# Cross attention on eight cores: the mask's transfer on SP, TensorE's order anew, and the last three half queries as fp32r products

## The chip, the cores and the metric

The program runs on the 8 cores of one Trainium2 chip. Each core takes 256 of the 2048 query rows and shares nothing with the others. The metric is the device time of the slowest core, in microseconds (us). Engines are TensorE (PE; PEld is its weight load), VectorE (DVE), ScalarE (ACT), GpSimd (POOL) and SyncE (SP, which here only issues transfers).

## What is computed

Grouped-query cross attention with residual and layer norm: 32 query heads share 8 key and value heads of width 16, and there are 64 context rows.

```python
q = hidden_state @ Wq + bq
k = encoder_hidden_state @ Wk + bk
v = encoder_hidden_state @ Wv + bv
scores = jnp.einsum('bkgld,bksd->bkgls', q, k) * scale
scores = scores + encoder_attention_mask[:, :, None, :, :]
attn = jax.nn.softmax(scores, axis=-1)
out = jnp.einsum('bkgls,bksd->bkgld', attn, v)
out = out.transpose(0, 3, 1, 2, 4).reshape(b, l, H)
out = out @ Wo + bo
x = out + hidden_state
return (x - mu) * jax.lax.rsqrt(var + EPS) * gamma + beta
```

## The kernel before

Each engine's instructions are written out by hand in the order in which it runs them, with semaphores between engines; nothing is scheduled by a tool.

The 512 query channels are four chunks c of 128 (8 heads each). For a chunk, `queries(c)` multiplies four 128x128 weight tiles k with the transposed input (128x256), in float32: TensorE runs each such product as two instructions, so a chunk shows as 8 in the trace and a half chunk as 4. ACT adds the bias (`add_queries`). `scores(c)` multiplies with a block-diagonal key matrix into two PSUM banks that ACT has filled with the mask (`place_mask`). DVE takes maxima over 32 columns (`peaks`), splits each into three bfloat16 parts and transposes them (`max_parts`, whose last step writes `max_rows`). `shift(c)` subtracts these on TensorE, ACT takes `exps(c)`, and `outputs(c)` multiplies with the values, whose 17th column gives the sum of weights; that takes 32 small instructions for a chunk. DVE divides (`invert_sums`, `divide`), `turn_outputs(c)` transposes, and `project(c)` multiplies with `wo`. For chunks 0 to 2 the projection is already made of three fp32r products, high by high, high by low and low by high: ACT rounds to fp32r (`o_high`, `wo_high`), and DVE and POOL subtract for the low parts (`o_low`, `wo_low`). The last chunk is projected in float32. The 256 rows are two tiles t of 128; `project(c, (t,))` is one of them. DVE then makes the layer norm tile by tile, and SP stores.

At the start, SP issues all inputs in one queue, `ctx_wk` first, except for the mask, which ACT's queue issues at the same moment. TensorE opens six PSUM banks with products of zeros (bfloat16, 128x512), spreads the mask over four groups with one product, and computes `keys()` once `ctx_wk` has landed. `keep_busy(n)` runs n more products of zeros that add nothing. `repeat_keys()` waits for DVE's bias add of the keys.

Where buffers are shared: queries 0 and 2 use bank `ps_w`, queries 1 `ps_y`, and queries 3 `ps_o`, which must first be free of the values (`v_ready`, ACT's four copies in `value_blocks`). `scores(2)` waits for the mask that ACT puts back into the bank after `exps(0)`.

Of the kernel before, what the change touches and what calls it, by code (L numbers as in the profile page):

```python
# [16 lines left out]
ALU = mybir.AluOpType  # L17
# [6 lines left out]
P = 128  # L24
# [29 lines left out]
def cross_attention(nc, mask_s, wq_x_top, x_low, ctx_wk, wv, wq, wo, x_n, bo, gamma_beta, out):  # L54
    with ExitStack() as ctx:
# [18 lines left out]
        x_top_sb = wq_x_top_sb[:, NK * P:].rearrange("p (k n) -> p k n", k=NK // 2)  # L74
        wq_first = wq_x_top_sb[:, 0:NK * P].rearrange("p (k n) -> p k n", k=NK)
        ones = sb("ones", [P, D])
        mask_pick = sb("mask_pick", [P, P])
# [44 lines left out]
        ctx_in = sem("ctx_in")  # L122
        wv_in = sem("wv_in")
        wq_in = [sem(f"wq_in{c}") for c in range(1, NC)]
        wo_in = [sem(f"wo_in{h}") for h in range(2)]
# [81 lines left out]
        @block.sync  # L207
        def _(sp):
            sp.dma_start(ctx_wk_raw[:], ctx_wk).then_inc(ctx_in, 16)
            sp.dma_start(wq_x_top_sb[:], wq_x_top).then_inc(x_top_in, 16)  # L210
            sp.dma_start(x_low_sb[:], x_low).then_inc(x_low_in, 16)
            sp.dma_start(wq_sb[:, 0], wq[0]).then_inc(wq_in[0], 16)
            sp.dma_start(wv_sb[:], wv).then_inc(wv_in, 16)
            for c in range(2, NC):
# [18 lines left out]
        def _(pe):  # L233
# [43 lines left out]
            def queries(c, ks=range(NK)):  # L277
                if c == 0:
                    pe.wait_ge(mask_kept, 1)
                    pe.wait_ge(x_top_in, 16)  # L280
                else:
                    pe.wait_ge(wq_in[c - 1], 16)
                weights = wq_first if c == 0 else wq_sb[:, c - 1]
                if c == 2:

                    pe.wait_ge(queries_added, 1)
                if c == 3:

                    pe.wait_ge(v_ready, GRP)
                for k in ks:  # L290
                    if c == 0 and k == NK // 2:
                        pe.wait_ge(x_low_in, 16)
                    last = mm(query_bank(c)[:, 0:T], weights[:, k, :], x_rows(k), start=k == 0 and c != 1, stop=k == NK - 1,  # L293
                              skip_group_check=True)
                if k == NK - 1:
                    last.then_inc(queries_done, 1)
# [87 lines left out]
            spread_mask()  # L384
            keep_busy(1, ps_y[:, 0, :])
            keys()
            keep_busy(1, ps_y[:, 0, :])
            repeat_keys()
            keep_busy(1, ps_y[:, 0, :])
            queries(0)  # L390
            queries(1, (0, 1))
            scores(0)
            queries(1, (2, 3))
            values()
            queries(2, (0, 1))
            turn_values()
            scores(1)
# [4 lines left out]
            scores(2)  # L402
            outputs(0)
            scores(3)
            shift(2)
            outputs(1)
            turn_outputs(0)
            outputs(2)
            shift(3)
            project(0)  # L410
            turn_outputs(1)
            turn_outputs(2)
            for t in range(NT):
                outputs(3, tiles=(t,))
            project(1, (0,))
            turn_outputs(3, (0,))
            project(2, (0,))
# [7 lines left out]
        def _(act):  # L425
# [6 lines left out]
            def value_blocks():  # L432
                act.wait_ge(v_done, 1)
                for g in range(GRP):
                    go(v_blk[:, :, :, g, 0:HD].rearrange("p k h d -> p h k d"), ps_o[:, 0:2 * P].rearrange("p (h k d) -> p h k d", h=2, k=KVH),
                       ACT.Copy, scale=early_sb[:, E_VHEAD + g:E_VHEAD + g + 1]).then_inc(v_ready, 1)

            def exps(c):
# [27 lines left out]

            act.dma_start(mask_s_sb[0:HALF, :], mask_s).then_inc(mask_in, 16)
            act.wait_ge(eps_set, 1)
# [8 lines left out]
            for q in range(QPC):  # L477
# [7 lines left out]
               ps_o[:, 0:S].rearrange("p (h o s) -> p h o s", h=2, o=1).broadcast_to([P, 2, GRP, HALF]),  # L485
               ACT.Identity, bias=early_sb[:, E_BV:E_BV + 1]).then_inc(vt_repeated, 1)
            add_queries(1)
            value_blocks()
            exps(0)
# [4 lines left out]
            place_mask(3)  # L494
            wo_high(0)
            act.wait_ge(y_opened, NT)
            place(0)
            exps(2)
            o_high(0)

            act.wait_ge(k_ready, NC)
            place(1)
            wo_high(1)
            wo_high(2)
            exps(3)
# [6 lines left out]
        def _(dve):  # L512
# [65 lines left out]
            for c in range(NC):  # L578
                key_block(c)
            dve.wait_ge(zeroed, 1)  # L580
            for c in range(2):
# [9 lines left out]
            for c in range(1, NC - 1):  # L591
                invert_sums(c)
                divide(c)
            o_low(1)
            o_low(2)
            for t in range(NT):
                tile = slice(t, t + 1)
                invert_sums(3, tile)
                divide(3, tile)

# [33 lines left out]
        def _(pool):  # L634
# [17 lines left out]
            def add_bias(t):  # L652
                gp.tensor_tensor(res[:, t, :], res[:, t, :], bo_sb[:], ALU.add).then_inc(res_ready, 1)  # L653

            pool.wait_ge(res_in, 16)
            pool.wait_ge(bo_in, 16)
# [79 lines left out]
```

## Time and profile before

| | us |
|---|---|
| median of 3 runs | 43.77 (43.72 to 43.79) |
| profiled execution | 44.19 |
| span of its slowest core, core 0 | 42.5 |
| outside that span | 1.7 |
| spans of the eight cores | 39.8 to 42.5 |
| PE busy on core 0 | 33.6 |
| DVE busy on core 0 | 21.3 |
| ACT busy on core 0 | 18.8 |
| POOL busy on core 0 | 9.4 |

The profile is of core 0. Its span is 2.7 us longer than that of core 4, although both run the same instructions, so the rows of the slowest core are to be read beside those of a fast one. TensorE's busy time is modelled from overlapping instructions; the time from one start to the next tells more.

### The profile page before, as it was taken

To read this page: it belongs to the slowest core of one execution; us is meant where nothing else is said; L and a number is where in the kernel's file an instruction comes from. 1 tells how busy PE (TensorE), PEld (TensorE's weight loads), DVE (VectorE), ACT (ScalarE), POOL (GpSimd) and SP (SyncE) were. 2 spreads that over 40 slices of the span, in tenths; PEclk is the share of its full clock that TensorE was granted. 3 is DMA by queue.
4 is the path that set the end of the run, shared out by engine and by line. 5 is a ranking of instruction groups with operands and counts; after the bars stand their busy time and mean duration, and the time that the engine had idled before them with its cause. 6 is when DMAs were issued, how large, how long until landed. Compare 5 with 4: busy or idle time off the path is not lost.

```text
span 42.5 us, 788 instructions; the slowest of 8 cores (39.8 to 42.5 us)
## 1 busy us (share of the span) xinstructions
PE 33.6 (79%) x291; PEld 22.4 (53%) x291; DVE 21.3 (50%) x59; ACT 18.8 (44%) x40; POOL 9.4 (22%) x16
## 2 busy tenths in 40 slices
PE   1994830999999999999999988999999999900000
PEld 1220300858886668758846844797788748100000
DVE  1870000024900399069602989999439119998800
ACT  0850069940022007699979964589860201000000
POOL 2570000200000000000199208304990000505000
PEclk9999999555999999999999999999999999999995
DMA  0079959998998996982000000000000000006061
GB/s 0 6 123 362 254 212 265 257 228 324 374 378 174 185 152 224 417 359 96 0 0 15 0 0 0 0 15 0 0 0 8 0 0 0 0 0 247 0 214 33
DMA packets 2211, 5.23 MB, mean 123 GB/s; under 512 B 256, under 2 KB 512, under 8 KB 2208
## 3 DMA queue, kind: packets, MB, share of 16 engines
q1 hardware_dynamic: 2160, 5.12, 41.6%
q10 hardware_dynamic: 48, 0.07, 1.0%
q8 instruction: 2, 0.03, 0.3%
q14 instruction: 1, 0.01, 0.1%
HBM read 4.66 MB, written 0.52 MB: 122 GB/s over the span
## 4 chain that ended last, share of the span: by engine, by line
PE 59%; DVE 16%; DMA 15%; issue 1%; DVEq 1%
DMA ctx_wk_raw<-ctx_wk 15%; PE ps_w L293 9%; PE ps_s L305 8%; PE ps_s L317 5%; PE ps_y L293 5%; PE ps_o L293 4%; PE ps_s L340 4%; DVE stats L603 3%; DVE centred L612 3%; DVE half_max L527 3%; DVE y L620 3%; PE ps_y L250 3%; PE ps_y L366 3%; PE ps_o L241 3%; PE ps_w L340 3%; PE ps_y L371 3%
## 5 line engine op out<-in xcount | busy, mean ns | idle before, releaser
L527 DVE TRANSPOSE_TENSOR_REDUCE half_max<-ps_s 128x16 f32<-128x512 f32 x8 | 5.2, 694 | 6.5 <-PE ps_s L305 6.5
L653 POOL TENSOR_TENSOR res<-res,bo_sb 128x512 f32<-128x512 f32 x2 | 2.5, 1266 | 13.5 <-DVE max_rows L562 13.5
L639 POOL TENSOR_TENSOR wo_lo<-wo_raw,wo_hi 128x512 fp32r<-128x512 f32 x3 | 3.8, 1277 | 4.4 <-ACT wo_hi L464 2.4
L441 ACT ACTIVATE probs<-ps_s 128x512 f32<-128x512 f32 x8 | 4.3, 597 | 0.9 <-PE ps_s L317 0.9
L305 PE MATMUL ps_s<-queries_t,k_blk 64*128 64x256 f32 x32 | 4.5, 401 | 0.0
L460 ACT ACTIVATE ps_s<-mask_sb 128x512 f32<-128x512 f32 x8 | 4.4, 604 | 0.1
L305 PEld LDWEIGHTS ps_s<-queries_t,k_blk 64*128 64x128 f32 x32 | 2.8, 186 | 1.2 <-issue 1.1
L371 PE MATMUL ps_y<-zeros 128*128 128x512 bf16 x5 | 2.6, 567 | 0.9 <-POOL zeros L641 0.9
L577 DVE TENSOR_SCALAR kt<-ps_o,ctx_wk_raw 128x64 f32<-128x64 f32 x1 | 0.3, 284 | 5.4 <-PE ps_o L241 5.4
L366 PE MATMUL ps_y<-wo_hi,o_hi 128*128 128x512 f32 x6 | 2.8, 463 | 0.0
L317 PE MATMUL ps_s<-max_rows,neg_pick 128*128 128x512 bf16 x8 | 2.4, 384 | 0.3 <-DVE max_rows L562 0.3
L430 ACT ACTIVATE queries_t<-ps_w,ctx_wk_raw 128x256 f32<-128x256 f32 x2 | 1.0, 488 | 3.5 <-PE ps_w L293 3.5
L671 POOL TENSOR_TENSOR rstd<-var_eps,neg_half 128x1 f32<-128x1 f32 x2 | 1.1, 560 | 6.2 <-DVE var_eps L609 6.2
L241 PE MATMUL ps_o<-ctx_wk_raw 128*64 128x64 f32 x16 | 1.1, 321 | 1.6 <-DMA ctx_wk_raw<-ctx_wk 1.6
L367 PE MATMUL ps_y<-wo_lo,o_hi 128*128 128x512 f32 x6 | 2.4, 398 | 0.0
L368 PE MATMUL ps_y<-wo_hi,o_lo 128*128 128x512 f32 x6 | 2.4, 392 | 0.0
L603 DVE BATCH_NORM_STATS2 stats<-ps_y 128x6 f32<-128x512 f32 x2 | 1.4, 696 | 1.8 <-PE ps_y L362 1.8
L241 PEld LDWEIGHTS ps_o<-ctx_wk_raw 128*64 128x64 f32 x16 | 0.9, 221 | 2.3 <-DMA ctx_wk_raw<-ctx_wk 2.3
L518 DVE TENSOR_TENSOR k_blk<-ps_y,ctx_wk_raw 128x256 f32<-128x256 f32 x4 | 1.4, 417 | 1.3 <-PE ps_y L250 1.3
L362 PE MATMUL ps_y<-wo_raw,o_last 128*128 128x512 f32 x4 | 2.0, 591 | 0.0
L371 PE MATMUL ps_s<-zeros 128*128 128x512 bf16 x4 | 1.9, 635 | 0.0
L484 ACT ACTIVATE vt_rep<-ps_o,ctx_wk_raw 128x256 f32<-128x256 f32 x1 | 0.5, 473 | 3.1 <-PE ps_o L266 3.1
(88 smaller groups left out, 63.6 us busy)
## 6 DMA issues: line engine op xcount, KB each, us to landing
wo_raw<-wo SPq DMA_DIRECT2D x2, 512.0 KB, 12.4
wq_sb<-wq SPq DMA_DIRECT2D x3, 256.0 KB, 8.8
wq_x_top_sb<-wq_x_top SPq DMA_DIRECT2D x1, 512.0 KB, 7.3
res<-x_n SPq DMA_DIRECT2D x1, 512.0 KB, 9.6
gamma_beta_sb<-gamma_beta SPq DMA_DIRECT2D x1, 512.0 KB, 13.1
ctx_wk_raw<-ctx_wk SPq DMA_DIRECT2D x1, 392.0 KB, 6.5
x_low_sb<-x_low SPq DMA_DIRECT2D x1, 256.0 KB, 7.5
wv_sb<-wv SPq DMA_DIRECT2D x1, 256.0 KB, 8.6
```

The source lines that it names most:

```text
L241: last = mm(ps_o[side, 0:S], ctx_wk_sb[:, k, S + side.start:S + side.stop], ctx_wk_sb[:, k, 0:S], start=k == 0, stop=k == NK - 1)
L293: last = mm(query_bank(c)[:, 0:T], weights[:, k, :], x_rows(k), start=k == 0 and c != 1, stop=k == NK - 1, skip_group_check=True)
L305: last = mm(ps_s[:, c % 2, q, half * T:(half + 1) * T], k_blk[r, c, half, :], queries_t[r, c, :], start=False, stop=half == 1, skip_group_ ...
L317: mm(ps_s[:, c % 2, q, :].rearrange("p (h n) -> p h n", h=2), neg_pick[:, q, :], rows, start=False, stop=True, skip_group_check=True).then ...
L340: last = mm(bank[side, at:at + GRP * VW], probs[:, c, q, half, t * P + side.start:t * P + side.stop], v_blk[:, QPC * c + q, half].rearrang ...
L366: mm(ps_y[:, t, :], oh, wo_hi[:, c, :], start=False, stop=False, skip_group_check=True)
L371: return mm(bank, zeros[:, 0:1].broadcast_to([P, P]), zeros[:, 0:1].broadcast_to([P, D]), start=True, stop=True, skip_group_check=True)
L441: go(probs[:, c, q].rearrange("p h n -> p (h n)"), ps_s[:, c % 2, q, :], ACT.Exp).then_inc(exp_done, 1)
L460: go(ps_s[:, c % 2, q, :], mask_sb[:], ACT.Copy).then_inc(mask_placed, 1)
L527: v.tensor_reduce(half_max[:, q], ps_s[:, c % 2, q, :].rearrange("p (h n r) -> p h n r", h=2, r=BLK), AX.X, ALU.max, apply_transpose=True) ...
L603: v.bn_stats(stats[:, t, :], ps_y[:, t, :]).then_inc(stats_done, 1)
L639: gp.tensor_tensor(wo_lo[:, c, :], wo_raw[:, c, :], wo_hi[:, c, :].bitcast(F32), ALU.subtract).then_inc(wo_lo_ready, 1)
```

## The change

Four things change.

The mask's transfer goes from ACT's queue to the head of SP's, so `ctx_wk` and all behind it are issued one transfer later; `wv` and the second weight chunk of the queries change places.

TensorE's order changes. There are three products of zeros between mask and keys in place of one, and none ahead of `queries(0)`. `values()` comes straight after `queries(0)`, `queries(1)` is no longer cut in two, the first half of `outputs(1)` goes ahead of `scores(3)`, and the end of the program is interleaved otherwise.

The second half of `queries(2)` (k = 2 and 3) and all of `queries(3)` become three fp32r products for each k. DVE rounds the input (`x_hi`, two casts of 128x512 between the key blocks and the first maxima), ACT rounds the weights (`wq_hi`), and POOL subtracts (`x_lo`, `wq_lo`).

On ACT and DVE the copies around `wo`, `place` and `o_low` are put into another order.

```diff
 sync:
+            sp.dma_start(mask_s_sb[0:HALF, :], mask_s).then_inc(mask_in, 16)
             sp.dma_start(ctx_wk_raw[:], ctx_wk).then_inc(ctx_in, 16)
             sp.dma_start(wq_x_top_sb[:], wq_x_top).then_inc(x_top_in, 16)
             sp.dma_start(x_low_sb[:], x_low).then_inc(x_low_in, 16)
+            sp.dma_start(wv_sb[:], wv).then_inc(wv_in, 16)
             sp.dma_start(wq_sb[:, 0], wq[0]).then_inc(wq_in[0], 16)
-            sp.dma_start(wv_sb[:], wv).then_inc(wv_in, 16)
 tensor, queries(c, ks):
+                if c == 3 or c == 2 and ks[0] > 0:
+                    pe.wait_ge(x_hi_ready, 2)
+                    pe.wait_ge(x_lo_ready, 2)
+                    pe.wait_ge(wq_hi_ready, c - 1)
+                    pe.wait_ge(wq_lo_ready, c - 1)
+                    for k in ks:
+                        wh, wl, xh, xl = wq_hi[:, c - 2, k, :], wq_lo[:, c - 2, k, :], x_hi[:, k, :], x_lo[:, k, :]
+                        mm(query_bank(c)[:, 0:T], wh, xh, start=c == 3 and k == 0, stop=False, skip_group_check=True)
+                        mm(query_bank(c)[:, 0:T], wh, xl, start=False, stop=False, skip_group_check=True)
+                        last = mm(query_bank(c)[:, 0:T], wl, xh, start=False, stop=k == NK - 1, skip_group_check=True)
+                    if k == NK - 1:
+                        last.then_inc(queries_done, 1)
+                    return
 tensor, the order:
             spread_mask()
-            keep_busy(1, ps_y[:, 0, :])
+            keep_busy(3, ps_y[:, 0, :])
             keys()
             keep_busy(1, ps_y[:, 0, :])
             repeat_keys()
-            keep_busy(1, ps_y[:, 0, :])
             queries(0)
-            queries(1, (0, 1))
+            values()
             scores(0)
-            queries(1, (2, 3))
-            values()
+            queries(1)
+            turn_values()
             queries(2, (0, 1))
-            turn_values()
             scores(1)
 ...
             outputs(0)
+            outputs(1, (0,))
             scores(3)
             shift(2)
-            outputs(1)
+            outputs(1, (1,))
             turn_outputs(0)
             outputs(2)
             shift(3)
-            project(0)
+            project(0, (0,))
             turn_outputs(1)
+            project(0, (1,))
             turn_outputs(2)
-            for t in range(NT):
-                outputs(3, tiles=(t,))
+            outputs(3, tiles=(0,))
             project(1, (0,))
+            outputs(3, tiles=(1,))
             turn_outputs(3, (0,))
 scalar:
+            def wq_high(c):
+                act.wait_ge(wq_in[c - 1], 16)
+                ks = slice(NK // 2 if c == 2 else 0, NK)
+                go(wq_hi[:, c - 2, ks], wq_sb[:, c - 1, ks], ACT.Copy).then_inc(wq_hi_ready, 1)
 ...
-            act.dma_start(mask_s_sb[0:HALF, :], mask_s).then_inc(mask_in, 16)
 ...
+            wq_high(2)
             add_queries(1)
+            wq_high(3)
             value_blocks()
 ...
-            wo_high(0)
             act.wait_ge(y_opened, NT)
             place(0)
+            wo_high(0)
             exps(2)
+            wo_high(1)
             o_high(0)
+            wo_high(2)
 
             act.wait_ge(k_ready, NC)
             place(1)
-            wo_high(1)
-            wo_high(2)
             exps(3)
 vector:
+            for h, landed in ((0, x_top_in), (1, x_low_in)):
+                dve.wait_ge(landed, 16)
+                v.tensor_copy(x_hi[:, h * NK // 2:(h + 1) * NK // 2, :], (x_top_sb, x_low_sb)[h][:]).then_inc(x_hi_ready, 1)
             dve.wait_ge(zeroed, 1)
 ...
             o_low(1)
+            invert_sums(3, slice(0, 1))
+            divide(3, slice(0, 1))
             o_low(2)
-            for t in range(NT):
-                tile = slice(t, t + 1)
-                invert_sums(3, tile)
-                divide(3, tile)
+            invert_sums(3, slice(1, 2))
+            divide(3, slice(1, 2))
 gpsimd:
+            for h in range(2):
+                pool.wait_ge(x_hi_ready, h + 1)
+                ks = slice(h * NK // 2, (h + 1) * NK // 2)
+                gp.tensor_tensor(x_lo[:, ks], (x_top_sb, x_low_sb)[h][:], x_hi[:, ks].bitcast(F32), ALU.subtract).then_inc(x_lo_ready, 1)
+            for c in (2, 3):
+                pool.wait_ge(wq_hi_ready, c - 1)
+                ks = slice(NK // 2 if c == 2 else 0, NK)
+                gp.tensor_tensor(wq_lo[:, c - 2, ks], wq_sb[:, c - 1, ks], wq_hi[:, c - 2, ks].bitcast(F32), ALU.subtract).then_inc(wq_lo_ready, 1)
             pool.wait_ge(res_in, 16)
```

TensorE from the mask's product to the first scores, before (L257 is `spread_mask`, L371 the zeros, L241 `keys`, L250 `repeat_keys`, L293 `queries`, L305 `scores`):

```order
L257 MATMUL ps_w<-mask_s_sb,mask_pick 128x512 [waits mask_pick_ready,mask_rest_zeroed,mask_in]
L371 MATMUL ps_y<-zeros 128x512
L241 MATMUL ps_o<-ctx_wk_raw 64x64 [waits ctx_in]
...
L371 MATMUL ps_y<-zeros 128x512
L250 MATMUL ps_y<-kt,pick 64x64 [waits kt_added,y_opened,pick_ready]
...
L371 MATMUL ps_y<-zeros 128x512
L293 MATMUL ps_w<-wq_x_top_sb 128x256 [waits x_top_in,mask_kept]
```

And the same place after the change (L266, L393, L250, L259, L315 in the same roles; L275 is `values`, L327 `scores`):

```order
L266 MATMUL ps_w<-mask_s_sb,mask_pick 128x512 [waits mask_pick_ready,mask_rest_zeroed,mask_in]
L393 MATMUL ps_y<-zeros 128x512 x3
L250 MATMUL ps_o<-ctx_wk_raw 64x64 [waits ctx_in]
...
L259 MATMUL ps_y<-kt,pick 64x64 x7
L315 MATMUL ps_w<-wq_x_top_sb 128x256 [waits x_top_in,mask_kept]
...
L275 MATMUL ps_o<-ctx_wk_raw,wv_sb 64x64 [waits kt_added,wv_in]
L275 MATMUL ps_o<-ctx_wk_raw,wv_sb 64x64 x7
L327 MATMUL ps_s<-queries_t,k_blk 128x256 [waits mask_placed,queries_added,k_ready]
```

Two products of zeros have moved in ahead of the keys, the one ahead of the queries is gone, and the values stand ahead of the first scores.

TensorE from `shift(0)` to `shift(1)`, before (L317 is `shift`):

```order
L317 MATMUL ps_s<-max_rows,neg_pick 128x512 [waits max_ready,neg_pick_ready]
L317 MATMUL ps_s<-max_rows,neg_pick 128x512
L293 MATMUL ps_w<-x_low_sb,wq_sb 128x256 [waits queries_added,wq_in2]
L293 MATMUL ps_w<-x_low_sb,wq_sb 128x256
L293 MATMUL ps_o<-wq_x_top_sb,wq_sb 128x256 [waits v_ready,wq_in3]
L293 MATMUL ps_o<-wq_x_top_sb,wq_sb 128x256
L293 MATMUL ps_o<-x_low_sb,wq_sb 128x256 x2
L317 MATMUL ps_s<-max_rows,neg_pick 128x512 [waits max_ready]
```

And after (L306 to L308 are the three products, L339 `shift`):

```order
L339 MATMUL ps_s<-max_rows,neg_pick 128x512
L306 MATMUL ps_w<-x_hi,wq_hi 128x256 [waits x_lo_ready,wq_hi_ready,x_hi_ready,wq_lo_ready,queries_added,wq_in2]
L307 MATMUL ps_w<-x_lo,wq_hi 128x256
L308 MATMUL ps_w<-x_hi,wq_lo 128x256
...
L306 MATMUL ps_o<-x_hi,wq_hi 128x256 [waits x_lo_ready,wq_hi_ready,x_hi_ready,wq_lo_ready,v_ready,wq_in3]
L307 MATMUL ps_o<-x_lo,wq_hi 128x256
L308 MATMUL ps_o<-x_hi,wq_lo 128x256
...
L339 MATMUL ps_s<-max_rows,neg_pick 128x512 [waits max_ready]
```

Six float32 products (twelve instructions in the trace) have become eighteen of fp32r, which also wait for DVE, ACT and POOL.

ACT from its first bias add to the first exponentials after the change (L452 is `add_queries`, L463 `wq_high`, L457 `value_blocks`, L468 `exps`):

```order
L452 ACTIVATE queries_t<-ps_w,ctx_wk_raw 128x256
L510 ACTIVATE vt_rep<-ps_o,ctx_wk_raw 128x256
L463 ACTIVATE wq_hi<-wq_sb 128x256
L452 ACTIVATE queries_t<-ps_y,ctx_wk_raw 128x256
L463 ACTIVATE wq_hi<-wq_sb 128x512
L457 ACTIVATE v_blk<-ps_o,ctx_wk_raw 128x2x8x16 x4
L468 ACTIVATE probs<-ps_s 128x512 x2
```

The two roundings of the weights stand ahead of the second bias add and of the value blocks; before, nothing stood there.

## Rows read from the trace of the kernel before

**Rows 1.** The page: TensorE's granted clock, core 0, 40 slices of the span.
```profile
PEclk9999999555999999999999999999999999999995
```

**Rows 2.** Spans and granted clocks of the cores.
```profile
core 0: 42.5 us, clock 0.948
...
core 4: 39.8 us, clock 0.998
```

**Rows 3.** PE in order of time, core 4: start us, us, what.
```profile
5.84 0.69 PE L241 MATMUL ps_o<-ctx_wk_raw 128*64 128x64 f32 x16
...
7.92 1.03 PE L293 MATMUL ps_w<-wq_x_top_sb 128*128 128x256 f32 x4
```

**Rows 4.** The same of core 0; in brackets, the idle time before.
```profile
4.39 1.13 PE L257 MATMUL ps_w<-mask_s_sb,mask_pick 128*128 128x512 f32 x2 [0.70 <-DMA mask_s_sb<-mask_s]
...
7.35 1.12 PE L241 MATMUL ps_o<-ctx_wk_raw 128*64 128x64 f32 x16 [1.62 <-DMA ctx_wk_raw<-ctx_wk]
...
10.48 1.15 PE L293 MATMUL ps_w<-wq_x_top_sb 128*128 128x256 f32 x4
```

**Rows 5.** Stretches of core 0: bounds, length, busy us by engine, granted clock, DMA.
```profile
3.90:7.30 3.40, 1.34 (x3) 0.40 (x3) 0.00 (x0) 1.65 (x3) 0.00 (x0) 1.00 1.03 260
7.30:10.70 3.40, 3.33 (x35) 2.54 (x36) 0.80 (x3) 1.72 (x5) 0.30 (x1) 0.50 0.97 269
```

**Rows 6.** The chain of waits, core 0: start us, us, what.
```profile
18.44 0.54 PE ps_s L317 x2
18.98 0.86 PE ps_w L293 x4
19.84 1.73 PE ps_o L293 x8
21.56 0.43 PE ps_s L317 x2
22.00 1.11 PE ps_s L305 x8
...
28.78 0.54 PE ps_s L317 x2
```

**Rows 7.** SP in order of time, core 0.
```profile
0.80 0.38 SPq L209 DMA_DIRECT2D ctx_wk_raw<-ctx_wk  x1
1.23 0.42 SPq L210 DMA_DIRECT2D wq_x_top_sb<-wq_x_top  x1
```

**Rows 8.** PE in order of time, core 1.
```profile
10.69 1.13 PE L293 MATMUL ps_y<-wq_x_top_sb,wq_sb 128*128 128x256 f32 x4 [0.96 <-DMA wq_sb<-wq]
```

**Rows 9.** The chain of waits, core 0: an fp32r product, and two transposes.
```profile
29.55 0.24 PE ps_y L367
...
30.71 0.22 PE ps_w L349 x2
```

**Rows 10.** DVE in order of time, core 0.
```profile
16.54 0.45 DVE L562 STREAM_TRANSPOSE max_rows<-max_cols 128x256 bf16<-128x256 bf16 x1
...
20.49 0.45 DVE L562 STREAM_TRANSPOSE max_rows<-max_cols 128x256 bf16<-128x256 bf16 x1
23.09 1.31 DVE L527 TRANSPOSE_TENSOR_REDUCE half_max<-ps_s 128x16 f32<-128x512 f32 x2 [2.15 <-PE ps_s L305]
...
28.15 0.45 DVE L562 STREAM_TRANSPOSE max_rows<-max_cols 128x256 bf16<-128x256 bf16 x1
```

**Rows 11.** Instructions by line and shape, core 0: count, busy us, mean ns.
```profile
L639 POOL TENSOR_TENSOR wo_lo<-wo_raw,wo_hi 128x512 fp32r<-128x512 f32 x3 | 3.8, 1277 | 4.4 <-ACT wo_hi L464 2.4 <-DVE max_rows L562 2.0
L464 ACT ACTIVATE wo_hi<-wo_raw 128x512 fp32r<-128x512 f32 x3 | 1.8, 626 | 0.0
```

**Rows 12.** ACT in order of time, core 0: the value blocks.
```profile
17.41 1.58 ACT L435 ACTIVATE v_blk<-ps_o,ctx_wk_raw 128x256 f32<-128x256 f32 x4 [0.43 <-PE ps_o L274]
```

**Rows 13.** The chain of waits, core 0: outputs(3), tile 0 and tile 1.
```profile
31.15 0.62 PE ps_o L340 x16
31.77 0.47 PE ps_s L340 x16
```

More of the change, by code:

```diff
@@ L75, in cross_attention @@
         wq_first = wq_x_top_sb[:, 0:NK * P].rearrange("p (k n) -> p k n", k=NK)
+        x_hi = sb("x_hi", [P, NK, T], F32R)
+        x_lo = sb("x_lo", [P, NK, T], F32R)
+        wq_hi = sb("wq_hi", [P, 2, NK, P], F32R)
+        wq_lo = sb("wq_lo", [P, 2, NK, P], F32R)
         ones = sb("ones", [P, D])
@@ L123, in cross_attention @@
         wv_in = sem("wv_in")
+        x_hi_ready = sem("x_hi_ready")
+        x_lo_ready = sem("x_lo_ready")
+        wq_hi_ready = sem("wq_hi_ready")
+        wq_lo_ready = sem("wq_lo_ready")
         wq_in = [sem(f"wq_in{c}") for c in range(1, NC)]
```

## The prediction, made before the changed kernel had run

> **What bounds the kernel now.** I read the page's line of granted clocks first: the reader is to see a hole of three slices near the start and full clock after it [rows 1]. The list of cores comes next: core 0, which sets the time, spans 42.5 us and core 4 39.8, on the same instructions [rows 2]. So 2.7 us of the slowest core's time are no work that the program demands. Where they arise, TensorE in order of time tells. On core 4 the keys begin at 5.84 and the first query product at 7.92, 2.08 later [rows 3]; on core 0 at 7.35 and 10.48, 3.13 later [rows 4]. From the first query product to the end of the span core 4 needs 39.8 - 7.92 = 31.9 us and core 0 42.5 - 10.48 = 32.0. All the difference between cores is therefore made before the queries: 1.5 us by when `ctx_wk` lands, and 1.05 by the clock. The stretches of core 0 show what came ahead of that: from 3.9 to 7.3 TensorE was granted 2.4 GHz and was busy for 1.34 of 3.40 us, with 0.70 of waiting for the mask and 1.62 for `ctx_wk` [rows 4]; in the next 3.4 us it was granted 1.2 GHz [rows 5].
>
> After that the chain of waits is TensorE nearly all the way to the last product, then DVE's layer norm. Time taken from TensorE between the queries and the projection is time saved as long as DVE's maxima don't come late. I call that part the body.
>
> **The start, on the slowest core.** Three terms.
> The mask no longer shares the queues with `ctx_wk`, and TensorE's opening zeros last until the mask is there, so the 0.70 us go; three products of zeros follow in place of one. For a core whose clock is not yet raised, this means TensorE is busy without a gap when it matters. If the hole goes, keys to queries take 2.08 in place of 3.13: **-1.05**.
> The product of zeros ahead of `queries(0)` is gone. Two products of that shape take 0.43 in a shift [rows 6], so one is **-0.22**.
> `ctx_wk` is issued 0.43 later, one transfer's distance on SP [rows 7]. It is between 0 (if the data lands by bandwidth, since the mask's bytes moved then anyway) and 0.43 late; I take the middle, rounded up, **+0.25**. The two added zeros cost 2 x 0.22 only on cores where `ctx_wk` has landed; the slowest waited 1.62 us for it, which covers them. A core like core 4 does pay them, and has 2.7 us to spare.
> Sum of the start: **-1.02**; bounds -1.27 and, if the hole stays, about +0.03.
>
> The swap of `wv` and the queries' weights has a floor of its own. Core 1 waited until 10.69 for the transfer that is fourth in SP's queue [rows 8]. Now `wv` stands there and is needed 1.73 (eight query instructions [rows 6]) after the first query product. If it lands on such a core at 10.9, the queries could as well have begun at 9.2, and the core ends at 9.2 + 31.9 less the body's gain. Core 0 would begin at 10.48 - 1.02 = 9.46. The stall stays just under the slowest core, but no faster start than about 9.2 pays.
>
> **The fp32r products.** Before, twelve instructions from `shift(0)` to `shift(1)` take 0.86 + 1.73 = 2.59 us, 0.216 each [rows 6]. Now there are 18. The nearest rows are an fp32r product of 512 columns, 0.24 (six in a row average 0.23), and a transpose of 128 columns with a 128x128 float32 weight load, 0.11 [rows 9]. With 256 columns a product streams half as much as the first, which gives 0.12, and the second gives 0.11 as the least that a load of that size lets through. I take 0.12: 18 x 0.12 = 2.16, **-0.43**. Bounds: 0.11 gives -0.61; 0.23, if the stream saves nothing, gives 18 x 0.23 = 4.14, +1.55.
>
> The row of the transposes could also be read as a load that nothing hides. The Trainium skill, "TensorE: Matmul & The Clock Gate", has that rule: under "LDWEIGHTS (loading the stationary operand)" a load of P columns takes P / 1.2 ns, and under "The mechanism" it overlaps running products only where the row group differs. By it, as an estimate, each product would cost 107 for the load and 107 for the stream. The 512-column rows speak against it here: 0.24 [rows 9] leaves next to nothing for an unhidden load.
>
> DVE limits what this can give. From the end of `scores(1)` (18.44, where `shift(0)` begins) to the end of DVE's transpose (20.49 + 0.45) [rows 10] it is 2.50; `shift(0)` and the new products take 0.54 + 2.16 = 2.70. So the gain stands, and at 0.11 each would run into DVE after 0.6.
>
> The helpers' work lies beside. DVE's two casts of 128x512 come between the key blocks and the first maxima; at the 0.65 us that a reduction of that size takes (two are 1.31 [rows 10]) they need 1.3 us, in a gap of about 1.8 until the first scores, and `max_rows` of chunk 0 is ready at 16.99 with its shift at 18.44 [rows 6, 10], 1.45 to spare. POOL needs 1.28 for 128x512 [rows 11]: x 3.5 = 4.5 us. Only the last 1.28 hangs on `wq_high(3)`, which ends some 1.6 us before the second half of `queries(2)`, and `queries(3)` comes 0.7 later still: about 1 us to spare. On ACT 0.63 [rows 11] and 0.4 stand ahead of the value blocks (1.58 [rows 12]); these now follow `turn_values()`, which comes a query half and 1.06 of scores before `shift(0)`, so the exponentials start within 0.1 of where they did. If that cover went, `add_queries(2)` would hold `scores(2)` by as much. I cost all this at nothing.
>
> **The rest of the order.** Up to `scores(1)` the same pieces run in another order, with one cut of a query fewer. A change between tile shapes costs 0.15 at the end of the kernel (0.62 against 0.47 for equal work [rows 13]); I take **-0.1**.
> The first half of `outputs(1)` fills the 0.3 us that TensorE waits for chunk 2's maxima. But DVE is busy without a gap from 23.09 to 28.60 [rows 10], so `shift(3)`, now at 28.78 [rows 6], can't begin before 28.65: **-0.13**, not -0.3.
> At the end the same pieces are interleaved more finely, and `outputs(3)` of tile 1 now stands between two projections: two more changes of shape at 0.15, **+0.3** on the way to tile 0's last product. Bounds: 0 and +0.4.
>
> Body: -0.43 - 0.1 - 0.13 + 0.3 = **-0.36**. With the start: 44.19 - 1.02 - 0.36 = 42.81 for the profiled execution. The median of 43.77 lies 0.42 below that; its slowest core must have lost less at the start, so less can be won back there. I take 0.2 off the gain: 43.77 - 1.18 = 42.6. The bound of about 42.4 from the late `wv` (9.2 + 31.9 - 0.36 + 1.7) lies close below.
>
> **Rivals.**
> *The hole stays on the slowest core.* For it: a core that already has full clock now ends mask and zeros earlier than `ctx_wk` lands, and then idles up to 2 us, where 2.1 us of idling in 3.4 came before the fall [rows 5]. Against it: more zeros, and it needs a core where both the raised clock comes early and `ctx_wk` late. Then keys to queries save only a product of zeros at 1.2 GHz and 0.25 is lost: start about -0.13. Sum 44.19 - 0.13 - 0.36 = 43.7 in a run like the profiled, some 43.4 as a median. Chance 0.22.
> *The weight load is not hidden.* If the load and the stream of every fp32r product add up, 0.11 + 0.11, the 18 take 18 x 0.215 = 3.87, +1.28 in place of -0.43. Body +1.35, with the start +0.33 on 44.19, so 44.3 after the same 0.2: slower. It decides from 0.195 us a product, where the 1.0 gained elsewhere is used up. It is the result of the skill's rule above, in this kernel's rows. Against it is the 0.24 for 512 columns. Chance 0.08.
> *More than forecast.* Products at 0.11, no cost at the end, `ctx_wk` not late: body -0.83, start -1.27, less the same 0.2: 43.77 - 1.9 = 41.9. The late `wv` must then land earlier too. Chance 0.15.
>
> **How the numbers follow.** Forecast 42.6, chance 0.55; the rivals 0.22 at 43.4, 0.15 at 41.9, 0.08 at 44.3. The range from 41.9 to 43.6 takes in all but the slower rival and the edges, 0.8 or a little more. 0.2% is 0.09 us, about what a measurement of this kernel can tell from no change. Faster by more: forecast, the better case, and nearly all of the first rival, 0.87. Within: 0.04, where the hole stays and the products give half. Slower: 0.09.
>
> **What would show it.** Start: no slice at half clock between the keys and the queries on the slowest core, and the spans of the cores closer together; wrong if the line still has its hole or `ctx_wk` lands over 0.4 later. Products: lines L306 to L308 start 0.12 apart and `shift(1)` begins 2.7 after `shift(0)`; at 0.2 or more the forecast falls. DVE's casts end before the first scores, and TensorE waits at L306 for neither POOL nor ACT; a wait there for `wq_lo` would break the cover. `shift(3)` waits for `max_rows`. From `shift(3)` to tile 0's last product it takes 0.3 more than before; if less, the forecast is too high.

## The result and the profile after

| | before | after |
|---|---|---|
| median | 43.78 us (4 runs) | 42.25 us (4 runs, 42.04 to 43.26) |
| ratio | | 0.964, 95% interval 0.958 to 0.969 |
| profiled execution | 44.19 us | 42.11 us |
| span of its slowest core | 42.5 us | 40.4 us |

The change makes the kernel faster by 3.6%. Some executions of either kernel come out slower than the rest; the ratios here leave those out, the medians do not.

The page, with the granted clock and its header, of the changed kernel:

```profile
span 40.4 us, 815 instructions; the slowest of 8 cores (39.5 to 40.4 us)
...
PE 33.3 (82%) x298; PEld 21.7 (54%) x298; DVE 22.1 (55%) x61; ACT 19.9 (49%) x42; POOL 13.9 (35%) x20
...
PEclk9999999999999999999999999999999999999999
```

The hole of [rows 1] is gone, and the cores now lie within 0.9 us of one another where they lay 2.7 apart [rows 2]. TensorE is busy for 0.3 us less in all.

TensorE in order of time, core 0 after, start and duration first, the idle time before in brackets (L266 the mask's product, L393 zeros, L250 keys, L315 queries, L275 values):

```profile
3.48 1.91 PE L266 MATMUL ps_w<-mask_s_sb,mask_pick 128*128 128x512 f32 x2
5.18 1.38 PE L393 MATMUL ps_y<-zeros 128*128 128x512 bf16 x3
6.49 0.69 PE L250 MATMUL ps_o<-ctx_wk_raw 128*64 128x64 f32 x16
...
8.35 1.13 PE L315 MATMUL ps_w<-wq_x_top_sb 128*128 128x256 f32 x4
...
10.70 0.69 PE L275 MATMUL ps_o<-ctx_wk_raw,wv_sb 128*64 128x64 f32 x16 [0.36 <-DMA wv_sb<-wv]
```

Beside [rows 4] this shows most of the gain. The mask is there when TensorE reaches it, at 3.48, and there is no idle time up to the keys; these take 0.69 in place of 1.12, and the first query product comes at 8.35 in place of 10.48, 2.1 us earlier. Then TensorE waits 0.36 for `wv`, the wait that the prediction's floor had named. The keys' start at 6.49 is set by the mask and three zeros now, no longer by `ctx_wk`.

The two transfers, core 0, from issue to landing in us (the last number), at first before and then after:

```profile
ctx_wk_raw<-ctx_wk SPq DMA_DIRECT2D x1, 392.0 KB, 6.5
mask_s_sb<-mask_s ACTq DMA_DIRECT2D x1, 64.0 KB, 3.6
```

```profile
ctx_wk_raw<-ctx_wk SPq DMA_DIRECT2D x1, 392.0 KB, 3.7
mask_s_sb<-mask_s SPq DMA_DIRECT2D x1, 64.0 KB, 1.8
```

The mask needs 1.8 to 1.9 on every core after, and needed 2.9 to 4.1 before. `ctx_wk` needed 3.4 to 6.5 before, and core 0 had the 6.5; after it is 3.3 to 4.2. So in this profile the quickest cores are as they were, and the late ones are gone.

The chain of waits after, core 0, from `shift(0)` to the last product of tile 0 (L339 is `shift`, L327 `scores`, L306 to L308 the three products, L384 the last projection):

```profile
16.52 0.54 PE ps_s L339 x2
17.06 0.12 PE ps_w L306
17.18 0.12 PE ps_w L307
17.30 0.12 PE ps_w L308
...
19.21 0.48 PE ps_s L339 x2
19.69 1.11 PE ps_s L327 x8
...
26.35 0.60 PE ps_s L339 x2
...
31.91 0.87 PE ps_y L384 x2
```

The eighteen products stand 0.12 apart. From `shift(0)` to the end of `scores(2)` it takes 20.80 - 16.52 = 4.28, where [rows 6] have 23.11 - 18.44 = 4.67, 0.39 more.

What the helpers cost stands in the rows of DVE and POOL after, core 0, in order of time (L610 the casts, L555 the maxima, L689 and L693 the subtractions):

```profile
9.79 0.42 DVE L610 CAST x_hi<-wq_x_top_sb 128x512 fp32r<-128x512 f32 x1
10.12 0.42 DVE L610 CAST x_hi<-x_low_sb 128x512 fp32r<-128x512 f32 x1
12.55 1.31 DVE L555 TRANSPOSE_TENSOR_REDUCE half_max<-ps_s 128x16 f32<-128x512 f32 x2 [2.01 <-PE ps_s L327]
```

```profile
12.87 0.72 POOL L693 TENSOR_TENSOR wq_lo<-wq_sb,wq_hi 128x256 fp32r<-128x256 f32 x1
15.48 1.26 POOL L693 TENSOR_TENSOR wq_lo<-wq_sb,wq_hi 128x512 fp32r<-128x512 f32 x1 [1.90 <-ACT wq_hi L463]
```

DVE idles 2.0 us behind its casts, and POOL's last subtraction ends at 16.74, 0.9 us before `queries(3)`, which needs it, begins at 17.61. Nothing of this is on the path.

A measure that helps from here on is the time from the first query product to the end of the span, core by core. Where no transfer is waited for behind the first query product, it is nearly the same on every core of a profile: 31.9 before (core 4: 39.8 - 7.92), 31.7 after (core 3: 40.2 - 8.46). Single cores of other profiles are up to 0.3 above that. So the body gave 0.2 us, and the start the rest.

### The profile page after: what moved, and what is told of

It is laid out like the page before. It is cut to its first block, busy times and chain, and to the rows that moved or that the text cites. A ratio compares the mean times of both kernels' runs of the same rounds, so it can differ in the third digit from the quotient of the medians.

```text
span 40.4 us, 815 instructions; the slowest of 8 cores (39.5 to 40.4 us)
## 1 busy us (share of the span) xinstructions
PE 33.3 (82%) x298; PEld 21.7 (54%) x298; DVE 22.1 (55%) x61; ACT 19.9 (49%) x42; POOL 13.9 (35%) x20
## 4 chain that ended last, share of the span: by engine, by line
PE 41%; DVE 23%; DMA 20%; SPq 4%; issue 3%; DVEq 1%
DMA wv_sb<-wv 20%; PE ps_s L327 8%; DVE half_max L555 6%; PE ps_y L315 5%; PE ps_s L339 4%; DVE stats L634 3%; DVE centred L643 3%; DVE y L651 3%; PE ps_y L388 3%; PE ps_y L390 2%; PE ps_y L389 2%; PE ps_y L384 2%; PE ps_w L315 2%; PE ps_o L275 2%; PE ps_o L362 2%
## 5 line engine op out<-in xcount | busy, mean ns | idle before, releaser
L555 DVE TRANSPOSE_TENSOR_REDUCE half_max<-ps_s 128x16 f32<-128x512 f32 x8 | 5.2, 693 | 5.3 <-PE ps_s L327 5.3
L468 ACT ACTIVATE probs<-ps_s 128x512 f32<-128x512 f32 x8 | 4.3, 598 | 1.1 <-PE ps_s L339 1.0
L327 PE MATMUL ps_s<-queries_t,k_blk 64*128 64x256 f32 x32 | 4.5, 402 | 0.0
L393 PE MATMUL ps_y<-zeros 128*128 128x512 bf16 x6 | 2.8, 570 | 0.9 <-POOL zeros L672 0.9
L327 PEld LDWEIGHTS ps_s<-queries_t,k_blk 64*128 64x128 f32 x32 | 2.8, 186 | 1.1 <-issue 0.8
L689 POOL TENSOR_TENSOR x_lo<-wq_x_top_sb,x_hi 128x512 fp32r<-128x512 f32 x1 | 1.4, 1377 | 5.0 <-DVE x_hi L610 5.0
L339 PE MATMUL ps_s<-max_rows,neg_pick 128*128 128x512 bf16 x8 | 2.4, 384 | 0.3 <-DVE max_rows L590 0.3
L693 POOL TENSOR_TENSOR wq_lo<-wq_sb,wq_hi 128x256 fp32r<-128x256 f32 (+1 forms) x2 | 2.0, 991 | 1.9 <-ACT wq_hi L463 1.9
L497 ACT ACTIVATE mask_sb<-ps_w 128x512 f32<-128x512 f32 x1 | 0.6, 597 | 3.1 <-PE ps_w L266 3.1
L384 PE MATMUL ps_y<-wo_raw,o_last 128*128 128x512 f32 x4 | 2.0, 591 | 0.0
L393 PEld LDWEIGHTS ps_y<-zeros 128*128 128x128 bf16 x6 | 0.7, 127 | 2.5 <-issue 1.5
L491 ACT ACTIVATE wo_hi<-wo_raw 128x512 fp32r<-128x512 f32 x3 | 1.9, 640 | 0.0
L393 PE MATMUL ps_s<-zeros 128*128 128x512 bf16 x4 | 1.9, 634 | 0.0
```

Source lines behind the costliest of these rows:

```text
L327: last = mm(ps_s[:, c % 2, q, half * T:(half + 1) * T], k_blk[r, c, half, :], queries_t[r, c, :], start=False, stop=half == 1, skip_group_ ...
L339: mm(ps_s[:, c % 2, q, :].rearrange("p (h n) -> p h n", h=2), neg_pick[:, q, :], rows, start=False, stop=True, skip_group_check=True).then ...
L384: mm(ps_y[:, t, :], o_last[:, t * P:(t + 1) * P], wo_raw[:, c, :], start=False, stop=True, skip_group_check=True).then_inc(y_done, 1)
L393: return mm(bank, zeros[:, 0:1].broadcast_to([P, P]), zeros[:, 0:1].broadcast_to([P, D]), start=True, stop=True, skip_group_check=True)
L468: go(probs[:, c, q].rearrange("p h n -> p (h n)"), ps_s[:, c % 2, q, :], ACT.Exp).then_inc(exp_done, 1)
L555: v.tensor_reduce(half_max[:, q], ps_s[:, c % 2, q, :].rearrange("p (h n r) -> p h n r", h=2, r=BLK), AX.X, ALU.max, apply_transpose=True) ...
```

## The experiments

**The mask at SP's head alone.**

```diff
 sync, before:
+            sp.dma_start(mask_s_sb[0:HALF, :], mask_s).then_inc(mask_in, 16)
             sp.dma_start(ctx_wk_raw[:], ctx_wk).then_inc(ctx_in, 16)
 scalar:
-            act.dma_start(mask_s_sb[0:HALF, :], mask_s).then_inc(mask_in, 16)
```

> The kernel before with the mask's transfer moved to the head of SP's queue, and nothing else changed. Theory (the mask as a transfer of its own on ACT's queue is what spread the landing of ctx_wk, 4.2 to 7.3 us, over the cores): ctx_wk lands by about 5.3 on every core, TensorE has no wait for the mask, and no core starts the queries later than about 8.6; the time falls by 1.2 to 1.8 us, to about 42.3. Rival (the late landing was chance of one execution, and the gain of the change is from more zeros holding the clock): ctx_wk still lands at 6.5 to 7.5 on some cores and the time falls by less than 0.5 us.

42.50 us as a median, 0.968 of before, interval 0.960 to 0.977; spans 39.8 to 40.6. One line gives nearly the whole gain. The slowest core's start, TensorE in order of time (L258 the mask's product, L242 keys, L294 queries):

```profile
3.48 1.92 PE L258 MATMUL ps_w<-mask_s_sb,mask_pick 128*128 128x512 f32 x2
5.19 0.63 PE L372 MATMUL ps_y<-zeros 128*128 128x512 bf16 x1
5.75 0.96 PE L242 MATMUL ps_o<-ctx_wk_raw 128*64 128x64 f32 x16
...
8.11 1.03 PE L294 MATMUL ps_w<-wq_x_top_sb 128*128 128x256 f32 x4
```

No core waits for the mask or starts its queries after 8.25, where before four of eight started after 9.3. `ctx_wk` needs 3.2 to 4.1 from issue to landing here.

**The changed kernel with the mask back on ACT's queue.**

```diff
 sync, after:
-            sp.dma_start(mask_s_sb[0:HALF, :], mask_s).then_inc(mask_in, 16)
 scalar:
+            act.dma_start(mask_s_sb[0:HALF, :], mask_s).then_inc(mask_in, 16)
```

> The changed kernel with the mask's transfer back on ACT's queue. Theory: the spread of landings returns (ctx_wk at over 6 us on some cores) and the time rises by about 1 us, to 43.2; three products of zeros may soften it. Rival (zeros and order carry the gain): no more than 0.3 us slower than the changed kernel, about 42.4.

44.13 us, 1.012 of before, interval 1.008 to 1.015: without the first line of the change all the rest makes the kernel slower. That is more than the theory asked for. TensorE on the slowest core, 7:

```profile
4.79 2.07 PE L265 MATMUL ps_w<-mask_s_sb,mask_pick 128*128 128x512 f32 x2 [1.10 <-DMA mask_s_sb<-mask_s]
6.65 1.49 PE L392 MATMUL ps_y<-zeros 128*128 128x512 bf16 x3
8.07 1.12 PE L249 MATMUL ps_o<-ctx_wk_raw 128*64 128x64 f32 x16
...
10.50 1.13 PE L314 MATMUL ps_w<-wq_x_top_sb 128*128 128x256 f32 x4
```

TensorE idles 1.10 ahead of the mask and then runs at half pace to the end of the keys: the mask's product takes 2.07 (1.08 to 1.13 at full pace), the zeros 1.49, the keys 1.12. The pace is read from these durations. The granted clock of this core reads 1.00 from 3.7 to 10.1; only on core 0 before do the profile's rows show 0.50 beside keys of 1.12 [rows 4, 5]. That these cores too run at 1.2 GHz is inferred from the equal durations. As far as the rows show, they didn't fall to that pace but began with it: on every core of the changed kernel the opening zeros are 0.43 apart (four from 1.77 to 3.48), and two products of that shape in a shift take 0.43 together. Here this pace lasts longer. The three zeros cost double in it, and `ctx_wk` isn't waited for at all. Cores 1, 3 and 4 show the same after 0.9 of idling and end at 41.9 to 42.0; core 2, which waited for nothing, ends at 39.0. From the queries on, all need 31.7 to 31.8.

The kernel before has the same on three cores besides core 0. Core 3, in order of time:

```profile
4.92 2.08 PE L257 MATMUL ps_w<-mask_s_sb,mask_pick 128*128 128x512 f32 x2 [1.23 <-DMA mask_s_sb<-mask_s]
...
7.35 1.12 PE L241 MATMUL ps_o<-ctx_wk_raw 128*64 128x64 f32 x16
```

Cores 5 and 7 show it after 0.62 and 0.52 of idling. But idling doesn't always bring it: core 6 waited 0.78 for the mask and had full pace in the product behind (1.12), as had core 0 after its 0.70 [rows 4].

**TensorE kept busy, the mask still late.** The kernel before with three zeros more ahead of the mask's product.

```diff
 tensor, before:
+            keep_busy(3, ps_y[:, 0, :])
             spread_mask()
             keep_busy(1, ps_y[:, 0, :])
```

> The kernel before, mask still on ACT's queue, with three more products of zeros ahead of the mask's product, so that TensorE has no idle time while the mask's transfer lands at 3.7 to 4.9. It tells apart what of the early mask counts. Theory (the gap ahead of the mask keeps TensorE's clock at 1.2 GHz for long after, on the slowest cores): no core computes its keys at 1.2 GHz for more than a fraction, and the time falls by 0.7 to 1.2 us although the mask is no earlier. Rival (what counts is that the mask and ctx_wk land earlier): 0.3 us or less, or slower, since 1.3 us of zeros at 1.2 GHz stand ahead of the mask.

43.21 against 44.10 us, 0.982, interval 0.974 to 0.990, about 0.8 us. TensorE on core 7 and on the slowest core, 0:

```profile
4.76 1.27 PE L257 MATMUL ps_w<-mask_s_sb,mask_pick 128*128 128x512 f32 x2
5.86 0.38 PE L371 MATMUL ps_y<-zeros 128*128 128x512 bf16 x1
6.17 0.69 PE L241 MATMUL ps_o<-ctx_wk_raw 128*64 128x64 f32 x16
```

```profile
6.98 0.69 PE L241 MATMUL ps_o<-ctx_wk_raw 128*64 128x64 f32 x16 [1.43 <-DMA ctx_wk_raw<-ctx_wk]
...
9.41 1.10 PE L293 MATMUL ps_w<-wq_x_top_sb 128*128 128x256 f32 x4 [0.18 <-DMA wq_x_top_sb<-wq_x_top]
```

The keys take 0.69 on all eight cores. So roughly half of the gain (0.8 of the 1.4 us that the mask's move gives alone; the interval allows 0.5 to 1.2) comes from closing the gap, though the mask is as late as before; the remainder goes with the early mask, by subtraction. Core 0 idles for 1.43 us behind the mask's product and the zero and keeps its clock here, granted full in all slices, where it fell before after 0.70 and 1.62 of idling [rows 4].

**Float32 products again**, and no casts or subtractions, at first by themselves, then with the changed kernel beside them.

```diff
 tensor, after:
-                if c == 3 or c == 2 and ks[0] > 0:
+                if False:
 scalar, and likewise the casts of vector and the subtractions of gpsimd:
-            wq_high(2)
...
-            wq_high(3)
```

> The changed kernel with the last three half queries as float32 products again, and without the casts and subtractions on DVE, ACT and POOL. Theory (18 products at 0.12 in place of 12 instructions at 0.216, nothing given back): 0.4 us slower than the changed kernel, from shift(0) to shift(1) 3.1 us in place of 2.7. Rival (DVE's casts, ACT's roundings or POOL's subtractions cost something elsewhere): less than 0.2 us slower, or no difference.

> The changed kernel with float32 products in the last three half queries and no splitting on the other engines, timed again with the changed kernel beside it. Theory: 0.4 us above the changed kernel (12 x 0.216 in place of 18 x 0.12). Rival (part of the 0.4 is given back at the next wait for DVE, or was taken by the helpers): 0.2 us or less.

First 43.05 us, 0.973 of before, interval 0.963 to 0.983. Then 42.88 us, 0.981, interval 0.975 to 0.988, beside the changed kernel's

> The changed kernel itself, so that the next three have it beside them on the same chip. Both theories: 0.96 to 0.97 of the kernel before, as at first.

42.43 us, 0.969, interval 0.963 to 0.976. The medians differ by 0.45. The chain of waits of the second run, core 1:

```profile
17.02 0.54 PE ps_s L339 x2
17.56 0.86 PE ps_w L315 x4
18.42 1.73 PE ps_o L315 x8
20.15 0.43 PE ps_s L339 x2
...
32.80 0.87 PE ps_y L384 x2
```

`shift(0)` to `shift(1)` is 3.13, and 2.69 after: 0.44. To tile 0's last projection it is 32.80 - 17.02 = 15.78, and 31.91 - 16.52 = 15.39 after: 0.39. So 0.05 is given back, and no more.

**Half products.** Each product of 256 columns cut into two of 128, so that the weights are loaded twice as often.

```diff
 tensor, after:
+                        for n in range(2):
+                            cols = slice(n * P, (n + 1) * P)
-                        mm(query_bank(c)[:, 0:T], wh, xh, start=c == 3 and k == 0, stop=False, skip_group_check=True)
+                            mm(query_bank(c)[:, cols], wh, xh[:, cols], start=c == 3 and k == 0 and n == 0, stop=False, skip_group_check=True)
...
```

> The changed kernel with each fp32r product of 256 columns cut into two of 128, same data, twice the weight loads. It measures the load by itself. Theory (loads run beside the products, and a product's distance is the longer of load and stream): 0.107 to 0.11 from one start to the next, as for the transposes, so shift(0) to shift(1) grows from 2.6 to about 4.3. Rival (a load of fp32r weights takes no longer than the stream of 128 columns): 0.06 each and no growth.

44.65 us in its one execution. TensorE in order of time, from the second product to the last:

```profile
17.70 0.27 PE L309 MATMUL ps_w<-x_lo,wq_hi 128*128 128x128 f32 x1
...
21.50 0.28 PE L310 MATMUL ps_o<-x_hi,wq_lo 128*128 128x128 f32 x1
21.61 0.61 PE L341 MATMUL ps_s<-max_rows,neg_pick 128*128 128x512 bf16 x2
```

35 steps take 21.61 - 17.70 = 3.91, 0.112 each. Half the columns cost 0.112 and the whole 0.12, so something other than the number of columns sets the pace at 128. The theory says that it is the load. A stream of fp32r that runs at half pace below 256 columns would give the same, and no run tells the two apart. That the load lies beside the stream at 256 doesn't hang on it: the fp32r products of 512 columns in the changed kernel's projection stand 0.233 apart (three from 26.96 to 27.66 in its chain). The 256 columns more cost 0.113, so of the 0.12 hardly 0.01 is left for anything but the columns.

**The end's order of before.**

```diff
 tensor, after:
-            outputs(3, tiles=(0,))
+            for t in range(NT):
+                outputs(3, tiles=(t,))
             project(1, (0,))
-            outputs(3, tiles=(1,))
```

> The changed kernel with both tiles of outputs(3) together again ahead of project(1, tile 0). Theory (each change of tile shape on TensorE costs about 0.15 us on the way to tile 0's last product): 0.25 to 0.3 us faster than the changed kernel, about 41.95, with tile 0's last product 6.1 us after shift(3) in place of 6.4. Rival (the finer interleaving covers a wait for o_low(1) or wo_low(1)): no faster, and TensorE idles ahead of project(1).

> The changed kernel with both tiles of outputs(3) together again ahead of project(1, tile 0), timed again with the changed kernel beside it. Theory (two changes of tile shape saved, 0.15 each): 0.25 to 0.3 us below the changed kernel. Rival (what was seen at first, 0.23, was the spread of the executions): within 0.1 us of it.

42.02 us, 0.957 of before, interval 0.947 to 0.967; and again 41.95, 0.962, interval 0.956 to 0.968, beside 0.969 of the changed kernel. The intervals overlap, the traces don't. The chain of the second run:

```profile
26.79 0.61 PE ps_s L339 x2
...
32.04 0.87 PE ps_y L384 x2
```

`shift(3)` to the start of tile 0's last product is 5.25 here and 5.56 after (26.35 to 31.91): 0.31. TensorE doesn't idle in this stretch in either. Queries to end is 31.4 on the cores without waits, against 31.7. By its medians this is the fastest version found.

**The old order of the first queries**, with the weights ahead of `wv` on SP.

```diff
 sync, after:
+            sp.dma_start(wq_sb[:, 0], wq[0]).then_inc(wq_in[0], 16)
             sp.dma_start(wv_sb[:], wv).then_inc(wv_in, 16)
-            sp.dma_start(wq_sb[:, 0], wq[0]).then_inc(wq_in[0], 16)
 tensor, after:
             queries(0)
-            values()
+            queries(1, (0, 1))
             scores(0)
-            queries(1)
-            turn_values()
+            queries(1, (2, 3))
+            values()
             queries(2, (0, 1))
+            turn_values()
             scores(1)
```

> The changed kernel with the order of before from queries(0) to scores(1) (first query chunk, half of the second, scores, other half, values) and with the second weight chunk ahead of wv on SP again. Theory (the place of wv in the queue is the floor: the changed kernel's TensorE waits up to 0.4 us for wv on its slowest core, and would wait as long for the weight chunk that now stands there): no change, within 0.15 us. Rival (values straight after the first chunk saves a cut, 0.1, and the fifth place in the queue suits the weights better): 0.2 to 0.4 us slower.

43.33 us, 0.982, interval 0.975 to 0.990, some 0.5 above the changed kernel's 0.969, whose interval ends at 0.976: my theory was wrong and the rival right. The profiled execution took 44.53 us, the longest of the six, so the wait on its slowest core is the price at its worst:

```profile
12.53 1.13 PE L315 MATMUL ps_y<-wq_x_top_sb,wq_sb 128*128 128x256 f32 x4 [1.55 <-DMA wq_sb<-wq]
```

In the changed kernel 0.6 us of values and 1.1 of scores stand between the first chunk and the need for these weights, and only `wv` is wanted at once. What such waits cost in a usual execution isn't shown. The steadier part is the rest: queries to end is 32.0 to 32.2 on the cores without waits, 0.3 above the changed kernel, though the pieces are the same. Of that, 0.2 lies ahead of `shift(0)` (7.95 from the first query product, against 7.75), and 0.1 behind `shift(1)`: on core 0 `scores(2)` begins at 19.06, after ACT's bias add for it has ended at 18.96. ACT is late there since the values come late. The prediction had named this cover. The run changes TensorE's order and SP's at once, and doesn't tell them apart.

**The zeros of before**, in the changed kernel and with the old end as well.

```diff
 tensor, after:
-            keep_busy(3, ps_y[:, 0, :])
+            keep_busy(1, ps_y[:, 0, :])
...
             repeat_keys()
+            keep_busy(1, ps_y[:, 0, :])
```

> The changed kernel with the zeros of before: one product ahead of the keys and one ahead of queries(0). Theory (with the mask early, the first query product waits for wq_x_top, landed at 7.4 to 8.4, so the place of the zeros costs and gains nothing): within 0.15 us of the changed kernel, 0.965 to 0.97 of the kernel before. Rival (three zeros keep the clock up on cores where ctx_wk lands after 6): 0.5 us slower or more.

> The run before the last with both tiles of outputs(3) together again as well: the fastest of what was tried, if the zeros cost nothing. Theory: 0.3 us below the changed kernel, 0.96 of the kernel before, and 0.3 below the kernel with the zeros of before alone. Rival (the zeros matter once the end is shorter): no better than 0.965.

42.96 us, 0.971, interval 0.963 to 0.978: not to be told from the changed kernel's 0.969, though a difference of 0.3 us could hide in that. Its slowest cores wait for `wq_x_top` (0.74 and 0.78 us) and start the queries at 9.0. On cores 2 and 6 the keys take 1.12, from 5.75 on, without a wait ahead of them. The last kernel came to 43.41 us, with executions from 42.28 to 44.43, so its verdict stays open. Its profile has one core, 1, whose keys start at 6.62 after 0.80 of waiting for `ctx_wk` and take 1.12, half pace:

```profile
6.62 1.12 PE L250 MATMUL ps_o<-ctx_wk_raw 128*64 128x64 f32 x16 [0.80 <-DMA ctx_wk_raw<-ctx_wk]
```

Its mask's product took 1.91, so this core was at half pace from the start and stayed there through the wait. With one zero and an early mask slow keys do still come. In no profile with three zeros and an early mask did the keys take more than 0.83, even where `ctx_wk` was waited for longer (1.18 on core 0 of the second run with the old end).

## Why the prediction was right, and where it was off

The forecast was 42.6 with a range of 41.9 to 43.6; 42.25 lies in it. The sum for the profiled execution was further off, 42.81 for 42.11. Nearly all of that lies in the start, where a transfer that had been late on the slowest core no longer was: luck, as far as the prediction goes.

**The start: right cause, wrong size.** Forecast was -1.02, measured -2.13 on core 0, less 0.36 of a new wait. From the keys to the queries it went from 3.13 to 8.35 - 6.49 = 1.86, which is -1.27 and just the -1.05 of the clock and the -0.22 of the zero. The step that failed is the third term, "`ctx_wk` is issued 0.43 later ... +0.25": the keys began at 6.49 in place of 7.35, -0.86. The transfer was issued 0.44 later (1.24 against 0.80), but landed 2.4 us earlier on this core, 3.7 behind its issue and not 6.5. No profile of a mask-first kernel has 6.5 again, but one has 5.6, with the keys at 6.92. Why core 0 was so late before isn't known. I had also read the mask's wait as one of several terms of equal standing. The experiments put it first: undone, the whole change loses, and a gap filled with zeros wins back 0.8 us.

**The floor by `wv`** was there, and lay lower than said: 0.36 of waiting on the slowest core, which ended at 40.4 where the floor had 40.7. `wv`, fifth in SP's queue now that the mask is first, was used at 10.70 and not at 10.9, and the first query chunk ahead of it took 1.99 (8.35 to 10.34) and not 1.73.

**The rival with the hole** did not come for this kernel, nor in the form described, a raised clock that falls, for any with an early mask. What came is keys at half pace on single cores of the two versions with one zero, one of them behind a wait as in the row above. The prediction gave this rival's start as +0.03 in one place and -0.13 in another; by its own terms, a zero at 0.40 less 0.25, it is -0.15. The two extra zeros may be insurance against slow keys; their average worth could not be measured.

**The products: right.** 0.12 each, and `shift(0)` to `shift(1)` went from 3.12 to 2.69, the -0.43 that stood there, with no wait for DVE, ACT or POOL; 0.39 of it reached the end. The bound by DVE held too: `max_rows` of chunk 1 ended at 19.03, 2.51 behind `shift(0)`, and `shift(1)` came at 19.21, 2.69 behind it, where 2.50 and 2.70 were foreseen.

**The unhidden load** fell: 0.12 at 256 columns has no room for a load of 0.11 beside a stream of 0.11 that wait for each other. The step of 0.112 in the half products fits the rule of the Trainium skill, "TensorE: Matmul & The Clock Gate", "LDWEIGHTS (loading the stationary operand)", by which a load of 128 columns takes 107 ns as an estimate, though no run shows that the step is the load. The list under "The mechanism" on that page of the Trainium skill has a load overlap only with products of another row group, and all 18 products use all 128 rows; here the measurement decides. The opening of the same section also names a background weight buffer as a target of early loads, and the 0.12 agrees with that.

**The order of the middle.** Of the -0.1 for one cut fewer little is left in the changed kernel: from the first query product to `shift(0)`, by the starts in order of time, it took 8.10 less the 0.36 of waiting, 7.74, and 7.77 on core 4 before. The first half chunk takes 0.96 now (8.35 to 9.31) and took 0.86 behind a product of zeros (core 4, 7.92 to 8.78), so taking that product away cost 0.1, which the prediction had not counted, and the order gained about as much. The -0.13 at `shift(3)` was -0.12 (20.80 to 26.35, against 23.11 to 28.78), held by DVE as said.

**The end.** +0.3 was predicted. The chains give +0.39 (5.56 against 5.17 from `shift(3)` to tile 0's last projection), the starts in order of time 5.39 against 5.09 on every core, within 0.02, so +0.30; the chain of after counts from a `shift(3)` that had waited, which makes the rest. And 0.31 goes when one line moves back. This part of the change is a loss, of the size forecast.

Together the body gave 0.15 to 0.2, not 0.36, and the start more than made up for it.

## What to carry to other kernels

When the slowest core has no more work than the others, compare the start of the same instruction on all cores before costing anything in the body: here one transfer's place in a queue was worth 1.4 us and all new arithmetic 0.4. A small transfer that TensorE's first real product needs is worth trying at the head of the queue, since here an idle stretch ahead of that product was paid twice on several cores, the second time as half pace behind it. And a change of many parts is worth taking apart even when it wins: one part here lost 0.3 us, and the kernel without it is the fastest.

## What was not expected

A small transfer (64 KB) issued at the same moment on another queue landed late: the mask's product waited until 3.9 to 4.9 us on most cores, while at the head of SP's queue it never began later than 3.54. Whether the shared queues or the issue beside `ctx_wk` cause that was not told apart.

The time of `ctx_wk` scatters over cores and executions, waited for up to 7.35 in one, 6.98 and 6.92 in others, and what sets it stays open; my first theory, that the mask's place alone did, is not borne out by the last, which has the mask first.

DVE casts 128x512 from float32 to fp32r in 0.42 us, against 0.65 for a reduction of that size from PSUM; I had taken the latter as its price.
